# The last two expert units given back by 0/1 products in PSUM, and part of the slot weights read into freed buffers

**Profiler page.** One profiled execution on the slowest core, in us unless ns is written; L12 is line 12 of the kernel. 1 busy time (PEld: TensorE's weight loads), 2 busy tenths in 40 slices (PEclk: granted clock), 3 DMA queues, 4 the chain that ended last, 5 costly groups with the idle time before them and its releaser, 6 DMA issues.

```text
span 467.6 us, 7990 instructions
## 1 busy us (share of the span) xinstructions
PE 387.4 (83%) x3062; PEld 261.3 (56%) x3062; DVE 150.2 (32%) x418; ACT 114.3 (24%) x255; POOL 89.5 (19%) x168
## 2 busy tenths in 40 slices
PE   1989886899989679999989897969999766767675
PEld 1757654466665458787746565546556534343434
DVE  1256670011115443342765756741010100000001
ACT  2213203233310252232023553232221110101010
POOL 2022235000006100000137712331310310201000
PEclk9999868699999698999999999789999989797978
DMA  8269951700001011323998004609999999999991
GB/s 222 54 166 393 302 135 38 171 19 16 16 21 39 3 34 51 94 57 88 420 419 356 0 4 146 259 0 353 411 416 409 415 411 419 412 416 414 414 377 43
DMA packets 35572, 98.56 MB, mean 211 GB/s; under 512 B 8674, under 2 KB 18595, under 8 KB 31962
## 3 DMA queue, kind: packets, MB, share of 16 engines
q1 hardware_dynamic: 34010, 97.26, 56.8%
q0 software_dynamic: 1536, 0.93, 0.9%
HBM read 95.53 MB, written 2.63 MB: 210 GB/s over the span
## 4 chain that ended last, share of the span: by engine, by line
PE 37%; issue 18%; SPq 17%; DVE 10%; DMA 7%; POOL 5%; ACT 4%; ACTq 0%; POOLq 0%; DVEq 0%
PE ps L520 34%; SPq L292 17%; DMA fc<-in_L_ffn_fc_weight 5%; POOL xsorted L1598 2%; POOL t L1603 2%; DMA fc<-in_x 2%; POOL rs L1551 1%; DMA t<-ysorted,place 1%; PE ps L798 1%; ACT fc L1391 1%; PE ps L936 1%; PE ps L644 1%; DVE st L988 1%; PE ps L534 1%; DVE shared L1019 1%
## 5 line engine op out<-in xcount | busy, mean ns | idle before, releaser
L520 PE MATMUL ps<-fc 128*111 128x192 f32 (+7 forms) x644 | 104.5, 390 | 5.8 <-DVE shared L1250 2.9
L520 PE MATMUL ps<-fc,shared 128*32 128x192 f32 (+3 forms) x1280 | 81.3, 400 | 28.5 <-DMA fc<-in_L_ffn_fc_weight 23.0
L520 PEld LDWEIGHTS ps<-fc 128*64 128x64 f32 (+4 forms) x644 | 69.3, 156 | 36.7 <-issue 22.4
L520 PEld LDWEIGHTS ps<-fc,shared 128*32 128x32 f32 (+2 forms) x1280 | 42.7, 118 | 63.8 <-issue 46.1
L520 PE MATMUL ps<-cst 128*128 128x384 f32 x122 | 43.9, 518 | 0.0
L520 PEld LDWEIGHTS ps<-cst 128*128 128x128 f32 x122 | 24.7, 205 | 17.0 <-issue 3.7
L1531 ACT ACTIVATE shared<-ps 128x384 f32<-128x384 f32 x16 | 7.0, 488 | 111.1 <-PE ps L520 111.1
L1348 DVE COPY shared<-ps 128x333 f32<-128x333 f32 x8 | 4.0, 506 | 93.0 <-PE ps L929 93.0
L1193 DVE SCALAR_TENSOR_TENSOR a<-ps,shared,a 111x192 f32<-111x192 f32 x48 | 20.0, 417 | 33.6 <-PE ps L520 33.4
L1550 POOL TENSOR_SCALAR ve<-mv 111x3 f32<-111x3 f32 x14 | 2.8, 200 | 143.9 <-DVE mv L992 143.1
L1638 POOL TENSOR_TENSOR shared<-shared,cst 111x128 f32<-111x128 f32 x48 | 17.6, 403 | 51.1 <-PE ps L929 51.1
(11 more groups left out here) (227 smaller groups left out, 442.7 us busy)
## 6 DMA issues: line engine op xcount, KB each, us to landing
fc<-in_L_ffn_fc_weight SPq DMA_DIRECT2D x64, 576.0 KB, 18.5
fc<-in_L_ffn_fc_weight SPq DMA_DIRECT2D x28, 1152.0 KB, 19.4
fc<-in_L_attn_W SPq DMA_DIRECT2D x4, 1152.0 KB
fc<-in_L_attn_W SPq DMA_DIRECT2D x4, 768.0 KB
fc<-in_L_ffn_down_w SPq DMA_DIRECT2D x16, 192.0 KB, 3.3
fc<-in_L_ffn_fc_weight SPq DMA_DIRECT2D x2, 1536.0 KB, 8.1
fc<-in_x SPq DMA_DIRECT2D x4, 432.0 KB, 8.3
fc<-in_L_attn_W SPq DMA_DIRECT2D x4, 384.0 KB
```

What stands on the lines that cost most here:

```text
L520: return pe.matmul(o, l, r, start=start, stop=stop, **k)
```

**Timings so far.**

- median of 3 runs: 467.17 us (466.24 to 469.65)
- the profiled execution's own time: 469.47 us
- span of its profile: 467.6 us
- busy: TensorE, VectorE, ScalarE, GpSimd: 387.4, 150.2, 114.3, 89.5 us
- HBM read: 95.53 MB
- five dependent VectorE adds of the prefix sum (L1149), from 61.18 us: 0.97 us
- three VectorE normalisations (L1301) beside GpSimd's fills, from 293.31 us; the next three: 3.08 us; 0.78 us
- table load before the first expert GELU, at 77.35 us: 1.28 us

**Task.**

```python
# x: (16, 96, 96, 3) -> 37 tokens x 192 per image, 592 rows in all
x = patches(x) @ W_proj + cls/pos                       # tokens
x = x + attention0(layernorm(x))                        # per token, over 12 heads
gates = softmax(layernorm(x) @ Wg); top1 = argmax(gates)
for e in range(8):                                      # top-1 experts, 192 -> 768 -> 192
    y = gelu(n @ W1[e] + b1[e]) @ W2[e] + b2[e]
    out = where(top1 == e, y, out)
x = x + out
x = x + ffn0(layernorm(x))                              # router, 8 experts of 256, top 2, in residual
x = x + attention1(layernorm(x))                        # softmax attention over tokens
# soft slots: 64 slots, each its own 192 -> 768 -> 192 network
s = dispatch(x, slots)                                  # softmax over tokens
s = gelu(s @ fc1_weight[slot] + fc1_bias) @ fc2_weight[slot] + fc2_bias
out = x + combine(x, slots) @ s                         # softmax over slots
```

**Patch.** The places of the tokens are spread over all partitions by a product with ones and a diagonal matrix, and compared with row numbers to give 0/1 matrices for the last two units (`hotT`). TensorE multiplies these with the units' results and adds them, with the expert bias, in PSUM; only the first seven units are stored, and the gathers wait for those. VectorE adds the gathered rows and then the sums. The rank of a token in its expert is summed by six products on TensorE in place of VectorE's running adds. Unit 2's transposes come after the first down product, ScalarE's first GELUs before the second unit's features, and the first hidden product of the feed-forward layer is split around the router's logits. In the slot layer one quarter of the last fc1 group goes to the buffer of `h` and `t`, and three fc2 slots of the last but one group to those of `xT`, `a` and `dmt`, ahead of the refills; half of the last group's second fc2 part is waited for separately. GpSimd's fills and the first slot products wait for other events.

```diff
-EARLY = 2
+EARLY = LATE = 2
...
+        hot_rows = carve(0, 128, EARLY * TT * UR)
+        hot = hot_rows[0:TR, :].rearrange("p (v t n) -> p v t n", v=EARLY, t=TT)
+        diag = hot[:, 0].rearrange("p t n -> p (t n)")[:, 0:NPAD].rearrange("p (t n) -> p t n", t=TT)
+        hotT = hot_rows[:, 0:LATE * NPAD].rearrange("p (v n) -> p v n", v=LATE)
...
+        fc1x = ht_rows[:, :].rearrange("p (c f) -> p c f", c=3)
+        fc2x = {slot: rows[:, 0:FT * D].rearrange("p (m d) -> p m d", m=FT)
+                for slot, rows in ((GS - 2, xT_rows), (GS - 1, a_rows), (GS - 3, dmt_rows))}
+
+        HF = FT * D // 2
+
+        def fc2x_load(sp, slot):
+            load(sp, fc2x[slot].rearrange("p m d -> p (m d)"), fc2d[NG - 2, slot], "ld_extra")
...
+            first = (UNITS - LATE) * RT
+            load(sp, ysorted[first:HOME], zeros[0:HOME - first], "sorted_zero")
...
-            for p in range(UNITS):
+            for p in range(UNITS - LATE):
                 sp.wait_ge(sem("y_out"), p + 1)
-                for u in range(2 if p < NE else 1):
+                for u in range(2):
                     load(sp, ysorted[HOME * u + RT * p:HOME * u + RT * p + RT], ys[RT * u:RT * u + RT, p], "st_sorted")
...
+            sp.wait_ge(sem("tp"), 3 * TURN["tok"] + 3)
+            load(sp, ht_rows[:, :], fc1d[NG - 1, QP - 1], "ld_extra")
+            sp.wait_ge(sem("disp_mm"), 2)
+            fc2x_load(sp, GS - 2)
+            sp.wait_ge(sem("y_mm"), 3)
+            fc2x_load(sp, GS - 1)
+            fc2x_load(sp, GS - 3)
+
+            def refill(u, g, last=False):
 
                 sp.wait_ge(sem("fc1_used"), g * 3 + 6)
                 bias1_load(sp, u, g + 2)
-                for q in range(QP):
+                for q in range(QP - (last and u == 1)):
                     fc1_load(sp, u, q, g + 2)
                 sp.wait_ge(sem("fc2_used"), g + 1)
                 bias2_load(sp, u, g + 2)
-                fc2_load(sp, u, g + 2)
+                for par in range(2):
+                    if last and u and par:
+                        break
+                    for q in range(QP):
+                        if not (last and u == 0 and 2 * q + par in fc2x):
+                            fc2_load(sp, u, g + 2, par * QP + q, par * QP + q + 1)
...
-            with sp.Fori(1, NG // 2 - 1) as g2:
+            with sp.Fori(1, NG // 2 - 2) as g2:
                 for u in range(2):
                     refill(u, g2 * 2 + u)
+            for u in range(2):
+                refill(u, NG - 4 + u, True)
+            for lo in (0, HF):
+                for q in range(QP):
+                    at_ = (2 * q + 1) * FT * D + lo
+                    load(sp, fc2[:, 1, at_:at_ + HF], fc2d[NG - 1, 2 * q + 1][:, lo:lo + HF],
+                         "ld_fc2_end" if lo else "ld_fc2_1_1")
...
+        def sums(tt):
+            return ps[0:TR, (2, 3, 7)[tt // 2], D * (tt % 2):D * (tt % 2) + D]
...
-            mm(ps[0:TR, 5, 0:TT * NE], ones, oh[:].rearrange("p t e -> p (t e)")).then_inc(sem("total_mm"), 1)
-            ins = mm(ps[0:TR, 6, TT * NE:2 * TT * NE], before, oh[:].rearrange("p t e -> p (t e)"))
+            onehot = oh[:].rearrange("p t e -> p (t e)")
+            mm(ps[0:TR, 5, 0:TT * NE], ones[:, 0:TR], onehot).then_inc(sem("total_mm"), 1)
+            ins = mm(ps[0:TR, 6, TT * NE:2 * TT * NE], before, onehot, True, True, skip_group_check=True)
+            for back in range(1, TT):
+                ins = mm(ps[0:TR, 6, (TT + back) * NE:2 * TT * NE], ones[:, 0:TR], onehot[:, 0:(TT - back) * NE], False,
+                         True, skip_group_check=True)
             ins.then_inc(sem("count_mm"), 1)
...
+            def give_back(v, first):
+
+                p = UNITS - LATE + v
+                n = UR if p < NE else RT
+                pe.wait_ge(sem("y_out"), p + 1)
+                for tt in range(TT):
+                    ins = mm(sums(tt), hotT[0:n, v, TR * tt:TR * tt + TR], ys[0:n, p], first and tt % 2 == 0, True,
+                             skip_group_check=True)
+                    if v == LATE - 1:
+                        ins.then_inc(sem("moe_acc"), 1)
...
-                if p + 2 < UNITS:
+                if 1 <= p < UNITS - 2:
                     x_transposes(p + 2)
                 if p + 1 < UNITS:
                     up(p + 1)
+                if p == UNITS - 1:
+                    for tt in range(TT):
+                        ins = pe.transpose(ps[0:NE, tt // 4, TR * (tt % 4):TR * (tt % 4) + TR], oh[:, tt, :],
+                                           idn[0:TR, 0:TR])
+                    ins.then_inc(sem("ohT_tp"), 1)
+                    pe.wait_ge(sem("late_hot"), 1)
+                    give_back(0, True)
                 down(p)
-            for tt in range(TT):
-                ins = pe.transpose(ps[0:NE, 7 if tt < 4 else 3, TR * (tt % 4):TR * (tt % 4) + TR], oh[:, tt, :],
-                                   idn[0:TR, 0:TR])
-            ins.then_inc(sem("ohT_tp"), 1)
+                if p == 0:
+                    x_transposes(EARLY)
+                if p == 2:
+                    pe.wait_ge(sem("diag"), 1)
+                    for tt in range(TT):
+                        ins = mm(ps[:, 2 + tt // 4, TR * (tt % 4):TR * (tt % 4) + TR], ones, diag[:, tt, :])
+                    ins.then_inc(sem("place_row"), 1)
             pe.wait_ge(sem("ohT"), 2)
             pe.wait_ge(sem("ld_b2"), 16)
             for tt in range(TT):
-                ins = mm(ps[0:TR, tt // 2, D * (tt % 2):D * (tt % 2) + D], ohT[:, TR * tt:TR * tt + TR], b2pad[:])
-            ins.then_inc(sem("b2_mm"), 1)
+                mm(sums(tt), ohT[:, TR * tt:TR * tt + TR], b2pad[:], False, True, skip_group_check=True)
+            give_back(1, False)
...
-            keep_clock(4, 17)
-            pe.wait_ge(sem("b2_added"), 1)
+            keep_clock(4, 8)
...
-            hidden(0, 0, None)
+            hidden(0, 0, None, (0,))
             pe.wait_ge(sem("router_h"), 2)
             for tt in range(TT):
                 ins = mm(ps[0:TR, 6, NE * tt:NE * tt + NE], rT[:, TR * tt:TR * tt + TR], w2s[:])
             ins.then_inc(sem("logits_mm"), 1)
+            hidden(0, 0, None, (1,))
...
-            pe.wait_ge(sem("y_copied"), 6)
 
             def group_pair(g2, last):
                 for u in range(2):
                     g = g2 * 2 + u
 
-                    pe.wait_ge(sem("yg"), g + 1)
-                    pe.wait_ge(sem(f"ld_fc1_{u}"), g2 * 16 * QP + 16 * QP)
+                    first_elsewhere, second_elsewhere = last and u == 1, last and u == 0
+                    pe.wait_ge(sem(f"ld_fc1_{u}"), g2 * 16 * QP + 16 * (QP - first_elsewhere))
+                    if second_elsewhere:
+                        pe.wait_ge(sem("ld_extra"), 16 * (1 + len(fc2x)))
                     for c in range(3):
+                        pe.wait_ge(sem("yg"), g2 * 6 + (u * 3 + c + 1))
...
-            step(dve.tensor_copy(run[:, 1:TT + 1], ps[0:TR, 5, 0:TT * NE].rearrange("p (t e) -> p t e", t=TT)))
-            for tt in range(2, TT + 1):
-                step(dve.tensor_tensor(run[:, tt], run[:, tt], run[:, tt - 1], ALU.add))
-            step(dve.tensor_tensor(count, bcast(run[:, TT], 2, LEVELS), bcast(level, 1, NE), ALU.is_gt))
+            step(dve.tensor_reduce(total, ps[0:TR, 5, 0:TT * NE].rearrange("p (t e) -> p e t", t=TT), X, ALU.add))
+            step(dve.tensor_tensor(count, bcast(total, 2, LEVELS), bcast(level, 1, NE), ALU.is_gt))
...
+                if p == UNITS - 1:
+                    dve.wait_ge(sem("ohT_tp"), 1)
+                    dve.wait_ge(sem("h_pads"), 1)
+                    dve.tensor_copy(ohT[0:NE, 0:4 * TR], ps[0:NE, 0, 0:4 * TR]).then_inc(sem("ohT"), 1)
+                    dve.tensor_copy(ohT[0:NE, 4 * TR:NPAD], ps[0:NE, 1, 0:2 * TR]).then_inc(sem("ohT"), 1)
                 dve.wait_ge(sem("moe_y_mm"), p + 1)
                 dve.tensor_copy(ys[:, p], ps[:, 6, 0:D]).then_inc(sem("y_out"), 1)
+                if p == 1:
+                    dve.wait_ge(sem("x_tp"), EARLY)
+                    for tt in range(TT):
+                        ins = dve.tensor_scalar(diag[:, tt, :], ident[0:TR, 0:TR], row_place[:, tt:tt + 1], None, ALU.mult)
+                    ins.then_inc(sem("diag"), 1)
+                if p == 3:
+                    dve.wait_ge(sem("place_row"), 1)
+                    for v in range(LATE):
+                        dve.tensor_scalar(hotT[:, v, 0:4 * TR], ps[:, 2, 0:4 * TR], const("late")[:, v:v + 1], None,
+                                          ALU.is_equal)
+                        ins = dve.tensor_scalar(hotT[:, v, 4 * TR:NPAD], ps[:, 3, 0:2 * TR], const("late")[:, v:v + 1],
+                                                None, ALU.is_equal)
+                    ins.then_inc(sem("late_hot"), 1)
+                if p == 4:
+                    step(dve.tensor_tensor(h[:], h[:], a[:], ALU.add))
...
                 dve.wait_ge(sem(f"moe_back{tt}"), 16)
```

(76 more changed lines are left out.)

51 lines of the change are left out of this document (19 added, 32 removed).

**After the run.** Change in run time: -3.1%.

The changed kernel takes 452.50 us, the median of four executions (454.92, 450.08, 449.55, 456.20), against 466.71 us of the kernel before. The ratio is 0.969 (95% interval 0.959 to 0.979). It is 14.2 us faster, and the forecast was 24. Its profiled execution took 454.92 us, with a span of 452.8 us at a mean granted clock of 0.940 (the others: 448.1 at 0.946, 447.7 at 0.950, 454.2 at 0.936).

A forecast was written before the change was run, and what follows sets the result against it. Bounds: the serial chain of nine expert units over TensorE, ScalarE and DMA, and the DMA-saturated slot weight stream. Terms 12 + 1.5 + 7.2 + 3 = 23.7 off 467.2 gave 443.5; predicted 443 us, 436 to 451 with 8 in 10.

The forecast's parts named there:

- 7 us from the new order: First expert units: TensorE work ahead of the DRAM read, earlier first GELU and shorter prefix sum together save 7 us.
- its strongest way to the other side: Extra reads and TensorE work delay the stream and drop the clock; only prefix steps stay, 469 us; slower 0.02.
- five VectorE steps less: Prefix sum in the expert layer: loses about five dependent VectorE steps of 0.2 us each, within the 7 us.
- Net 5 us: End of the expert units: gathers released by the seventh unit, less added TensorE and VectorE work, save 5 us.
- 10 us less 3 for TensorE and 4 for VectorE: End of expert units: gathers start some 10 us earlier; added products cost about 3 us, six more adds 4.
- Splitting the first hidden product: Feed-forward router: the split shortens the router by 1.5 us.
- 10.2 us were forecast: Slot layer: 7.2 us from the weight stream and 3 ahead of it, from moved fills and an earlier first product.
- 7.2 us were forecast: Slot weight stream: 2.95 MB read into idle buffers beforehand shortens the saturated DMA stream by 7.2 us.

The follow-up runs named there:

- the run with the early read: The changed kernel with units 3 to 8 loaded early from another DRAM tensor, so their read waits for no scatter; 450.84 us, ratio 0.962 to the kernel before.

**Why the prediction was wrong.**

**What made the kernel faster.** The measured gain is 14.2 us, and 14.8 between the two profiled executions. By their stages the slot layer and what leads to it gave 11.7: 7.6 from the first weight refill to the end, and 4.1 ahead of that refill. The expert layer gave 3.7, and 0.6 was lost between the two. Two runs isolate the causes. With all slot weights back in the regular refills the part from the first refill to the end took 151.3 us in place of 144.65, so reading 2.95 MB early into freed buffers is worth 6.6 us; the six traces with the early reads lie within 144.5 to 144.9. With all nine units stored and gathered, and no products, the kernel took 461.23 us in place of 452.50, and the stretch from the third unit to the start of the feed-forward router 60.0 us in place of 52.4, which six traces show to within 0.01 us. In the kernel before, which stored all units as well but added the gathered rows one by one as they came, it was 57.0.

**Where the forecast failed: the first expert units.** The forecast took 7 us from the new order there and got none: from the one-hot product to the third unit's hidden transposes it was 37.04 us before and 37.22 after. It looked at the one wait for DMA that the trace of before showed, 2.10 us, and moved TensorE's work ahead of it. It did not ask when the next read would be needed. That read, units 3 to 8, was issued within some 2 us of the first and used to be wanted at 92 us; the new order wants it 7 us earlier. It became the wait, 3.23 us, and the granted clock, 1.00 in the 40 matmuls ahead of it, was 0.51 in the 40 behind it, so 1.2 in place of 2.4 GHz. Those took 9.00 us; at full clock they take 4.76. With that read taken from other data, so that it waits for nothing, the same stretch took 30.06 us and the 40 matmuls 4.76, which is the 7 us; 4.9 of them are the wait of before and the 2.84 us that its 40 matmuls lost. With the old order put back, and a wait of 1.80 us with 8.69 us for the matmuls, it took 37.76. So the order can bring the 7 us, and a wait that the forecast had not seen took them back whole in the profiled execution. The forecast did name a clock that drops where waits move, as its strongest way to the other side, but gave it no price in the sum.

**Why it is not lost every time.** Six traces share the new order. Where the wait was 1.35 us or less the 40 matmuls took 4.76 us; where it was 2.14 us or more they took 7.62 to 9.00. The read is issued 19.8 us after the one-hot product in all of them that have it, and TensorE could go on between 26.05 and 27.68 us after it, so the read's own time differs by 1.6 us between executions. From the one-hot product to the root of the normalisation before the router the difference is 5.8 us (89.60 against 83.78) between two executions that run the same program so far. The four executions of the changed kernel fall into pairs, about 450 and 455.5 us, and the mean clock is lower in the slower pair. That this wait makes the pairs fits in size, but only one of the four has a trace, so it is argued and not shown. It can't be the whole of the spread: with the wait taken away altogether the four executions still took 444.96 to 456.57 us. Reading the feed-forward weights ahead of these units gave a wait of 0.60 us in its trace and 448.72 to 449.01 us in three of four executions, but nothing shows that the edit and not luck with the read made it so. The Trainium skill says in "TensorE: Matmul & The Clock Gate", under "What's actually happening", that the array's clock is released by activity and is at half rate without it; the traces agree, with 9.00 us at a granted clock of 0.51 against 4.76 at 1.00 for the same 40 matmuls.

**The prefix sum on TensorE.** The forecast counted five VectorE steps less. VectorE did lose them, but then waited 0.64 us for the added products: from the one-hot product to the finished places there are 4.27 us in place of 4.78, so the gain is 0.5. TensorE paid more: its products there took 2.75 us in place of 0.95, and the first pick, which stands behind ten filler products on TensorE, started 7.69 us after the one-hot product, where it had been 6.40.

**The end of the expert units.** Net 5 us were forecast and 4.6 came, though not as described. The forecast's own terms, 10 us less 3 for TensorE and 4 for VectorE, add to 3, so part of the hit is luck. Against the third unit's start the gathers began 7.7 us earlier and their last rows were in about 8.6 us earlier (at about 145.2 in place of 153.04). VectorE's part behind them grew from 1.2 us to 5.3, about the 4 us of the forecast, and that leaves the 4.6. The added TensorE work measured 3.4 us (from the third unit to the end of the last product with bias or results, 46.5 us against 43.1), near the forecast's 3, but it cost next to nothing: it ended at 144.67, some 0.5 us ahead of the last rows. VectorE stood behind a transpose that TensorE reached only then, and added all gathered rows in one piece from 145.22. Five of those six adds could have run during the gathers; that they cost 1.4 us is an estimate from the trace (six take 1.69 us).

**The router.** Splitting the first hidden product was to save 1.5 us and cost 0.4. The logits came 2.5 us earlier after the root (the normalisation's start, 154.26 before and 150.52 after), but ScalarE still had all four GELUs of the first expert ahead of the exponential in its program, and the second pair now came later. Before, and then in the changed kernel:

```profile
168.41 0.21 DVE L1229 TENSOR_TENSOR shared<-ps,shared 111x48 f32<-111x48 f32 x1 [9.57 <-PE ps L520]
...
169.29 0.24 ACT L1502 ACTIVATE shared<-shared 111x48 f32<-111x48 f32 x1
```

```profile
162.14 0.21 DVE L1315 TENSOR_TENSOR shared<-ps,shared 111x48 f32<-111x48 f32 x1 [7.05 <-PE ps L562]
...
163.77 0.91 ACT L1597 ACTIVATE fc<-ps,shared 128x296 f32<-128x296 f32 x2 [2.00 <-PE ps L562]
164.69 1.28 ACT L1602 ACT_TABLE_LOAD   x1
...
165.99 0.24 ACT L1602 ACTIVATE shared<-shared 111x48 f32<-111x48 f32 x1
```

The exponential at 165.99 stands 15.47 us behind the root, and before the change it was 15.03. With the exponential put between the two pairs of GELUs it ran 0.94 us after the logits in place of 3.85, and the gates were ready 2.9 us earlier. Even so the first expert's second product came only 0.1 us earlier after the logits (8.81 us against 8.92), since TensorE then waited 2.33 us for the GELUs and ran the second expert's product in 4.96 us in place of 3.27. So the exponential's place explains why the split brought nothing, but two things hold this stage, and moving one alone is not shown to pay.

**The slot layer.** 10.2 us were forecast and 11.7 came. Ahead of the refills, the fills on GpSimd no longer meet the first three operations of VectorE's normalisation, which take 0.78 us in place of 3.08. The Trainium skill states in "SBUF — State Buffer", under "Who interferes with whom", that a VectorE tensor_scalar in a two-port mode and GpSimd block each other for whole instructions; the trace of before agrees, with 3.08 against 0.78 us. Of these 2.3 us, 1.7 reach the next stage. The fills meet six later operations instead, 2.02 us in place of 1.46, for which nothing waits. Of the 4.1 us gained ahead of the refills, a further 1.1 come from the first slot product's earlier start, and 1.3 from that product at full clock. This last part is not the change's alone: from the residual's product, which opens this stage, to the first refill five traces of the new arrangement took 21.4 to 21.8 us, but two others 24.10 at a granted clock of 0.79 and 25.65 at 0.68, and the kernel before 25.58 at 0.80. Between the two traces at a like clock the gain there was 1.5 us, at the usual one 4. In the stream, 7.2 us were forecast. The last group's first product started 5.0 us earlier against the first refill; from there TensorE was the limit, since its product waited for no weights. The remaining 2.6 us of the 7.6 came behind it, where those 48 matmuls ran at a granted clock of 1.00 from 433.9 to 438.0 us, in place of 6.74 us at 0.59 behind the wait.

**The sum.** The forecast was 12 for the expert layer (7 for the new order of the first units, 5 for the end), 1.5 for the router, 10.2 for the slot layer. The traces give 3.7, -0.6 for all up to the second attention, and 11.7. Of the 9 us missed, the first units' term is 7; the router is 2, and the slot layer gives 1.5 back. The range also ended too low: its upper end of 451 us allowed for no execution in which the clock falls, and two of the four took 454.9 and 456.2.

**What to carry to other kernels.**

When work is moved ahead of a wait, look up in the same trace when the next transfer behind that wait was wanted, and price the new order with it: the wait moves to whatever arrives second. In these traces waits of 1.80 to 3.23 us on TensorE cost themselves and 2.8 to 4.2 us more in the 40 matmuls behind them, and waits of 0.60 and 1.35 us cost only themselves, so shortening such a wait can pay more than its own length. Splitting a producer helps only if the consumer's own program order lets the result through. And when an edit is judged by a stage, start the count at the first event that the edit can move: with the exponential moved, 2.3 of the 2.4 us gained lay ahead of it.

**What the runs showed of the hardware.**

The granted clock varies between executions of one program, and in stages that an edit does not touch: in the run with the early read the stage from 285 to 315 us had a clock of 0.74, against 0.94 in the changed kernel, and together with the stage of feed-forward and attention (94.1 us against 90.6) that took 8 us back from a change that had gained 7 where it was made. The four executions of one program lay up to 11.6 us apart (444.96 to 456.57 us in that run), so the stages of the traces tell more than the totals.

The table load ahead of the exponential took 1.28 us, followed its GELU after 0.01 us and let the exponential start 0.02 us behind it. No further pause appears at it.
